# Routed experts: the activations' high half turned by a transposing transfer, the low half by TensorE

## The diff under test

The high half `ahi` of a block's activations is turned by a transposing transfer from SBUF to SBUF, issued by SP after the store of the outputs. It waits for `ahi` and for the down projection that read the old contents of `actT`. TensorE turns the low half alone, and ScalarE copies that half alone. ScalarE waits for the transfer of two blocks earlier before it overwrites `ahi`, and the down projection waits for the transfer of its block.

```diff
+            def turn_high(n, u, nr):
+                if nr >= 2:
+                    alone(sp, y_done, n + (U_ROUTED - 1))
+                alone(sp, ahi_ready, n + (U_ROUTED + 1))
+                sp.dma_start(actT[u][:, 0, :].rearrange("p (c r) -> p c r", c=INTER // P), ahi[u][:], transpose=True).then_inc(high_turned[u], 16)
+
             def rows_step(n, nr):
                 if nr + 2 < BLK:
                     next_rows(n + 2, nr % 2)
                 if 0 <= nr - 2 < BLK:
                     store_rows(n - 2, nr % 2)
+                if nr < BLK:
+                    turn_high(n, nr % 2, nr)
                 m, mr = n - (KV_LAG + 2), nr - (KV_LAG + 2)
...
-            def expert_hi(idx, u, freed):
+            def expert_hi(idx, u, freed, turned=None):
                 if freed:
                     a.wait_ge(y_done, idx - 1)
+                if turned is not None:
+                    alone(a, high_turned[u], turned)
                 a.wait_ge(act_ready, idx + 1)
                 a.activation(ahi[u][:], act[u][:], ACT.Copy).then_inc(ahi_ready, 1)
...
             def act_out(n, u):
                 a.wait_ge(at_full, n + 1)
-                a.activation(actT[u][:].rearrange("p h i -> p (h i)"), ps[:, 5, :].bitcast(F16), ACT.Copy).then_inc(at_ready, 1)
+                a.activation(actT[u][:, 1, :], ps[:, 5, :].bitcast(F16)[:, 0:INTER], ACT.Copy).then_inc(at_ready, 1)
...
-                for half, src in enumerate((ahi, alo)):
-                    for ic in range(INTER // P):
-                        at_i = half * INTER + ic * P
-                        mm = pe.transpose(ps[:, 5, :].bitcast(F16)[:, at_i:at_i + P], src[u][:, ic * P:(ic + 1) * P], ident16)
+                for ic in range(INTER // P):
+                    at_i = slice(ic * P, (ic + 1) * P)
+                    mm = pe.transpose(ps[:, 5, :].bitcast(F16)[:, at_i], alo[u][:, at_i], ident16)
                 mm.then_inc(at_full, 1)
 
             def routed_down(n, u, off, nr):
                 if nr >= 2:
                     alone(pe, ys_ready, n - 1)
+                alone(pe, high_turned[u], n * 8 + (16 - 8 * u))
                 pe.wait_ge(at_ready, n + 1)
```

More of the change, by code:

```diff
@@ L404, in build @@
         at_full, at_ready = sem("at_full"), sem("at_ready")
+        high_turned = [sem(f"high_turned{i}") for i in range(2)]
         xs_loaded = [sem(f"xs_loaded{i}") for i in range(2)]
@@ L958, in routed_step @@
                 if nr < BLK:
-                    expert_hi(n + U_ROUTED, u, False)
+                    expert_hi(n + U_ROUTED, u, False, n * 8 - 8 * u if nr >= 2 else None)
                 if 0 <= nr - 1 < BLK:
```

## The program it belongs to

```python
logits = x @ router_w
top_logits, top_indices = jax.lax.top_k(logits, TOPK)        # TOPK = 2 of E = 8
scores = jax.nn.softmax(top_logits, axis=-1)
...
for e in range(E):
    mask = (expert_ids == e)[:, None]
    f1 = permuted * mask @ w1[e]                              # 256 -> 2 x 512
    g, u = jnp.split(f1, 2, axis=-1)
    act = jax.nn.silu(g) * u                                  # 512 wide
    out = out + jnp.where(mask, act @ w2[e], 0.0)             # 512 -> 256
```

## The kernel as it stood

| what | before |
|---|---|
| time, median of 3 runs | 774.61 us (773.55 to 775.7) |
| the profiled execution: its time, its span | 778.03 us, 776.1 us |
| PE busy | 680.2 us (88%) |
| DVE, ACT, POOL busy | 509.2, 438.3, 340.1 us |
| share of PE in the chain that ended last | 57% |
| PE busy from 405 to 495 us (routed blocks) | 90.00 of 90 us |
| granted TensorE clock there | 1.00 |
| DMA share there | 0.54, 0.52, 0.52 |

### One profiled run, no edit

The page is one execution under the profiler, slowest core; times in us unless marked ns, Lnnn a source line. Parts: engine busy times, 40 slices in busy tenths (PEclk is TensorE's granted clock), DMA queues, the critical chain, the costliest instruction groups (busy, mean ns, idle before and its releaser), DMA issues.

```text
span 776.1 us, 19035 instructions
## 1 busy us (share of the span) xinstructions
PE 680.2 (88%) x5965; PEld 461.9 (60%) x5966; DVE 509.2 (66%) x1130; ACT 438.3 (56%) x837; POOL 340.1 (44%) x338
## 2 busy tenths in 40 slices
PE   3679999999999599989999999989997999567785
PEld 2457767767766456545666666655565899334443
DVE  6768878887885786533233232325777888878885
ACT  3468877887878455425555555553333433047774
POOL 3046556666667007710334444305750566214442
PEclk9789999999999589999999999999999999759999
DMA  6633434334340004421455554527651450000011
GB/s 191 199 111 97 136 117 125 102 118 117 99 125 3 22 22 146 143 73 48 130 175 155 162 170 151 176 92 246 209 176 49 150 183 1 0 1 13 22 35 42
DMA packets 76116, 83.99 MB, mean 108 GB/s; under 512 B 28578, under 2 KB 61218, under 8 KB 76068
## 3 DMA queue, kind: packets, MB, share of 16 engines
q1 hardware_dynamic: 72996, 74.98, 31.5%
q0 software_dynamic: 3072, 8.39, 3.2%
HBM read 43.90 MB, written 29.10 MB: 94 GB/s over the span
## 4 chain that ended last, share of the span: by engine, by line
PE 57%; DVE 21%; issue 8%; ACT 7%; DMA 3%; DVEq 1%; SPq 1%; POOL 1%; ACTq 1%; PEldq 0%; POOLq 0%; PEld 0%
PE ps L1642 5%; PE ps L1644 5%; PE ps L1643 5%; PE ps L1761 5%; PE ps L1692 5%; PE ps L1694 4%; PE ps L1693 4%; DVE smax L1150 3%; PE ps L1762 2%; PE ps L1704 2%; PE ps L1569 2%; PE ps L1584 2%; PE ps L1585 2%; PE ps L1571 2%; PE ps L1549 2%
## 5 line engine op out<-in xcount | busy, mean ns | idle before, releaser
L731 POOL TENSOR_TENSOR plo<-probs,phi 128x512 f16<-128x512 f32 x96 | 115.8, 1215 | 85.9 <-ACT probs L883 85.2
L1282 DVE SCALAR_TENSOR_TENSOR act<-ps,sil 128x512 f32<-128x512 f32 x71 | 49.0, 690 | 121.0 <-ACT sil L919 120.9
L880 ACT ACTIVATE phi<-ps 128x512 f16<-128x512 f32 x128 | 77.5, 605 | 35.0 <-PE ps L1585 33.2
L919 ACT ACTIVATE sil<-ps 128x512 f32<-128x512 f32 x71 | 42.3, 595 | 94.2 <-PE ps L1694 56.6
L773 POOL TENSOR_TENSOR kvs<-wstage 128x512 f32<-128x512 f32 x32 | 42.2, 1319 | 112.3 <-DMA wstage<-in_keys 79.6
L1150 DVE TENSOR_REDUCE smax<-ps 128x4 f32<-128x512 f32 x128 | 85.7, 680 | 7.7 <-PE ps L1571 7.6
L925 ACT ACTIVATE ahi<-act 128x512 f16<-128x512 f32 x71 | 44.7, 630 | 60.8 <-DVE act L1282 60.8
L883 ACT ACTIVATE probs<-ps 128x512 f32<-128x512 f32 x128 | 77.2, 603 | 1.4 <-POOL plo L731 1.4
L1286 DVE TENSOR_TENSOR alo<-act,ahi 128x512 f16<-128x512 f32 x71 | 49.4, 695 | 43.1 <-ACT ahi L925 43.1
L1692 PE MATMUL ps<-whi,xsT 128*128 x156 | 59.9, 384 | 4.1 <-issue 4.0
L1569 PE MATMUL ps<-mqk,c 128*128 128x512 f16 x128 | 50.3, 393 | 13.8 <-DMA qst<-zeros 8.7
(11 more groups left out here) (251 smaller groups left out, 2013.8 us busy)
## 6 DMA issues: line engine op xcount, KB each, us to landing
wstage<-in_experts SPq DMA_DIRECT2D x32, 384.0 KB, 3.3
kv_rows<-kvs SPq DMA_DIRECT2D x32, 384.0 KB, 2.5
kv<-kv_rows SPq DMA_DIRECT2D x16, 768.0 KB, 4.4
y_rows<-ys SPq DMA_DIRECT2D x39, 128.0 KB, 1.7
x_rows<-zeros SPq DMA_DIRECT2D x7, 640.0 KB, 4.8
wstage<-in_experts SPq DMA_DIRECT2D x16, 192.0 KB, 2.4
ctxT<-in_ctxT SPq DMA_DIRECT2D x8, 256.0 KB, 2.8
qst<-qhi SPq DMA_DIRECT2D x16, 128.0 KB
```

The costliest lines, as they stand in the source:

```text
L731: pool.tensor_tensor(plo[:, tr % 4, :], probs[:, tr % 2, :], phi[:, tr % 4, :], ALU.subtract).then_inc(plo_ready[0], 1)
L880: a.activation(phi[:, tr % 4, :], ps[:, 2 + tr % 2, :], ACT.Exp, scale=SCALE)
```

## On the chip

Slower: a run takes 2.0% more time than it did.

The kernel became slower: 790.49 us (median of 4 runs, 789.2 to 793.5) against 774.33 us (773.55 to 775.7), a ratio of 1.0202 with a 95% interval of 1.0181 to 1.0224. The profiled execution of the changed kernel spans 789.7 us, 13.6 us more than before; the profiled execution before was itself 3.7 us above the median of its kernel (778.03 us).

What follows compares the result with a forecast made beforehand. TensorE set the time before; with the change, SP's issue would bound the 32 product blocks. 10.2 - 2.6 - 1.6 gave 6 us more: 780 us, range 765 to 792 us, slower by over 0.3% at 0.63.

Steps and rivals of the forecast that it cites:

- a credit of 4.2 us: Set against 10.2 us more: 2.6 us that the queue may first fall behind, and 1.6 us saved in seven other blocks.
- SP needs about 3.3 us: SP's queue per block of 4.43 us: 1.90 us other work, the rows' load's 1.20 us, a pause of some 0.2 us.
- The turn costs 1.20 us and 0.2 to 0.3 us for its two waits: The added transposing transfer on SP, bringing SP to 4.7 to 4.8 us per block, above TensorE's 4.43 us before.
- 32 x 0.32 = 10.2 us: In 32 blocks that also store products and load keys, issue on SP becomes the bound: 0.32 us more each.
- The queue may first fall behind by about 2.6 us: Before TensorE starves: a load issued at 433.07 us lands 2.6 us later; its block starts at about 438.4 us.
- the seven other blocks save 0.22 us each, 1.6 us: Blocks outside the 32 that store products and load keys gain the time of TensorE's removed turns.
- The change removes four, 0.22 us for each of 39 blocks, 8.8 us in all: Four of TensorE's eight turns per routed block leave the path; 8.8 us is all the change can take off.
- the way named to the other side: Transfer from SBUF issues in say 0.6 us, SP keeps up, nearly all 8.8 us comes home; faster by over 0.3%: 0.27.
- The landing of the turn itself should hide: From the new transfer's issue to its use lie over 6 us, against some 3 us to land.
- The two slow risks: The turn could land late behind the product store, or TensorE's pauses could lower its clock; no separate chance given.

## Afterwards

### Why the prediction missed the size

The prediction said slower, and it was slower; it said 6 us and it was 16 us. Two terms of its sum failed: SP's time per block was put too low, and a credit of 4.2 us set against the loss did not come. The main cause is the one it named: SP's queue cannot issue all the transfers of a block in the time of a block. After the change SP issues without a break, 4.90 us per block against 4.41 us that TensorE paced before, and the 31 steps between product stores take 152.0 us instead of 136.6. TensorE then waits for rows whose load was issued too late, and falls from 90.00 to 78.77 us busy of 90. Making the new transfer a plain copy of the same bytes cut its issue from 1.19 to 0.49 us and the step to 4.35 us (ratio 0.9967 to the kernel before, where the change has 1.0202); giving only the outputs' store to ScalarE's queue cut the step to 4.53 us (ratio 1.0053).

Point by point:

- "SP needs about 3.3 us" for the rest of a block, that is the output store, the product store, the keys and the rows' load with their pauses: right for the kernel before, by two errors that cancel. From the output store to the next rows' load the two blocks of SP's loop took 1.90 and 1.69 us (422.34 to 424.24 and 426.83 to 428.52), 1.80 on average and not 1.90, and the pause behind the rows' load, as read after the change, is 0.30 us and not 0.2: with the load's 1.20 us, 3.30 us.
- "The turn costs 1.20 us and 0.2 to 0.3 us for its two waits": this is the term that was too small, and with it SP's 4.7 to 4.8 us. The turn's issue took 1.19 us, as forecast. But the block of SP grew from 3.30 to 4.93 us, by 1.63 us. Averaged over 380 to 500 us, the way from the output store to the product store, where the turn was put in, grew from 0.56 to 2.07 us, 1.51 us in all, the upper end of the forecast; the other pieces, taken as unchanged, grew by 0.13 us more (the product store's issue from 0.33 to 0.37 and 0.40 us, the way from the keys' load to the rows' load from 0.71 to 0.79 us). Why they grew was not tried. Against TensorE's 4.41 us the mean step was 4.90 us, so 32 x 0.32 = 10.2 us was 31 x 0.49 = 15.4 us (the last figure from the unrounded lengths). On a queue with no slack a tenth of a microsecond in a pause counts 31 times.
- "The queue may first fall behind by about 2.6 us", and "the seven other blocks save 0.22 us each, 1.6 us": this credit of 4.2 us came to 0.3 us, the second step that failed. The stretch ahead of the first product store took 28.6 us for 28.2, the one behind the last 11.5 for 12.2. The last output store ahead of the first product store did come 1.43 us earlier (372.26 for 373.69 us), but the turn's issue stands between the two, so the product store began at 374.3 us in both kernels. At the far end TensorE waited for rows up to its last block: the last rows' load landed 3.94 us after its issue, where 2.7 us was usual (why, no run shows), and the last turn's landing added a wait of 1.3 us. So the lead that the loads had was used up, and nearly none of it was left as time saved.
- "The change removes four, 0.22 us for each of 39 blocks, 8.8 us in all": as time given back, this step was wrong even without the transfer. With the four turns left out and nothing put in their place the kernel took 779.13 us, a ratio of 1.0030 (1.0003 to 1.0058). They had covered the work of TensorE's sequencer behind them, a read of the weight offset of a later block (0.30 us) and its register work. With that read moved into the up projection, the same kernel took 764.12 us, a ratio of 0.9861, and the kernel with all eight turns and the same move 772.75 us: the difference, 8.6 us, is the 8.8 us of the forecast. Why the pauses with the late read came to somewhat more than the time of the turns (4.51 us per block for 4.41) is open. So the way named to the other side, an issue so short that SP keeps up and 766 us, was not reached by a faster issue alone: with the plain copy, issued in 0.49 us, it was 773.84 us. SP's own work was still 4.23 us per block there, and TensorE's weight loads paused 8.9 us ahead of the up projections. In the changed kernel itself this step cost nothing more, since SP was the bound there: with all eight turns put back beside the transfer the step was 4.88 us.
- "The landing of the turn itself should hide": right in the product blocks, where it landed in 2.5 us and TensorE did not wait for it; wrong for the last block, whose down projection waited 1.3 us for it.
- The two slow risks, a late landing behind the product store and a lowered clock, did not come in the product blocks: from 380 to 500 us no turn took more than 2.5 us to land, and the granted clock was 1.00 before and after.

Two pages of the Trainium skill bear on how this is read. Its page "Perfetto Trace Analysis" says, under "Per-engine timelines", that for an instruction of a sequencer alone the profiler reports the execution and neither the fetch, the wait nor the propagation of the semaphore around it. The trace fits: between SP's issues lie register instructions with "issue" pieces of mostly 0.03 to 0.06 us around each, and it is these that a sum of issue durations leaves out (1.19, 0.40, 0.35, 1.20 and 0.34 us add up to 3.5 of the 4.9). Its page "Advanced Engine Details and Errata" says, under "Sequencer Loop", that a sequencer pushes an engine's instructions into a queue and carries out control instructions itself. The trace fits: in the kernel with four turns and the late read, that read's register work kept TensorE's sequencer until 430.3 us and the array's next weight load came at 430.66 us, 0.31 us after the one before had ended.

What stays open: with the plain copy the step was 4.35 us, with the four turns left out alone 4.51 us, and the pause ahead of the down projection showed in the second only. Both have four turns and the late read; what set the one apart from the other was not tried. Giving the outputs' store to ScalarE's queue left a step of 4.53 us in a trace in which SP waited again and TensorE paused, and what paced that kernel was not found either. Nor was the change run with the early read and enough issues taken off SP, which by these runs is the way in which it might pay.

### What to carry to other kernels

A queue that issues transfers is an engine with a budget: add up from issue to issue, pauses and the loop's turn included and over two rounds of the loop, and compare the sum with the block's time before you add one; here the block had 1.1 us left (4.41 - 3.30), and a transposing issue of 1.2 us took 1.6 us of the queue, pauses included. Before you count the time of matmuls that you take away, look at what the sequencer does right behind them (register reads, address work, the jump), because short matmuls may be what hides it, and move that work behind long ones first. Here TensorE was busy for all of the stretch and still gave back the time of the removed matmuls only once its sequencer's read had been moved.

### What the runs showed of the hardware that was not expected

- A transposing transfer of 128x512 fp16 elements held SP's queue for 1.19 us from SBUF and 1.20 us from DRAM; a plain transfer of the same 128 KB from SBUF to SBUF held it for 0.49 us. The landing differed little: 2.5, 2.7 and 2.0 us.
- Reading one register from SBUF on TensorE's sequencer (0.30 us) cost 0.40 us per block where it followed four turns of 0.056 us each and 0.08 us where it followed eight, against the same read in the middle of twelve matmuls that start 0.22 us apart. There, with four turns, the weight loads had two short pauses of 0.2 us and one of 1.8 us beside a wait for ScalarE in the whole stretch, and none with eight.
- Taking four of eight short matmuls away, with nothing in their place, gained nothing: the kernel took 1.0030 times as long (1.0003 to 1.0058), and in the traces 4.51 us per block for 4.41.
